# Householder steps with a two-column product ahead of the row product, a sum scaled by tau, and a grid reciprocal moved ahead of the update of A

## The chip, the cores and the metric

The kernel runs on all 8 cores of one Trainium2 chip. The time is the device time of the slowest core in microseconds (us). Each core has a tensor engine (PE in the profile), a vector engine (DVE), a scalar engine (ACT) and GpSimd (POOL). Each runs its own list of instructions in the order in which the program writes them, and they wait for each other by semaphores.

## What is computed

The reference is a small graph network on x (128, 128, 128) with one adjacency matrix adj (128, 128). Each core works on 16 of the 128 batch entries, and every core does the whole eigenvector work for itself:

```python
deg = sum(A, axis=0) + sum(A, axis=1) - diagonal(A)
L = diag(deg) - A;  L_norm = d_inv_sqrt[:, None] * L * d_inv_sqrt[None, :]
_, U = eigh(L_norm)                       # 128 x 128
agg = einsum('mn,bnd->bmd', U.T, relu(layernorm(x)))
x = x + einsum('nm,bmd->bnd', U, relu(agg @ W1 + b1) @ W2 + b2)
x = x + gnn_with_four_window_lstms(relu(layernorm(x)), adj)
```

## The kernel before

The eigenvectors come from a tridiagonalisation of the Laplacian A (N = 128) by STEPS = 126 Householder steps, one after the other, and then from a bisection on the tridiagonal matrix, inverse iteration and the products with U; after that the layers and the LSTMs. The change touches the Householder steps alone, and the diagonal and pivots that they hand on.

Step k works on the columns from w = k + 1. So its width falls from 127 to 2. The vector of the step is x_col, a column that stands behind an identity matrix in one of two tiles (ident_x). What the engines do in a step, under the names of the code:

- PE: the row product (x_col broadcast, times ident_x[:, w:N + 1]) gives in every partition the row x and, in its last column, the norm of x. A filler product keep_warm follows (warm_plan says how many columns), which writes a bank that nobody reads. Then, once A of the step before is ready, the product of A with x_col (col), the row x A (rowx), filler, the row v A (av) once V is there, filler, and in some steps small products of the setup (setup_tensor; among them one transposition of a weight block in each of the steps 40 to 67). The fp32 products run in two passes and appear as x2.
- ACT: sigma, the root of the norm, the copy x_row of the whole row product with the norm, neg_e2, inv_below, y_scaled, pab, x_row_tau, p_betas.
- DVE: beta (the sign of alpha = x[w] with sigma), the reciprocal inv_sigma, den, alpha + beta, the reciprocal tau, q_col, the sum m over rowx times x_row (tensor_tensor_reduce, two instructions), the next x_col, k_col, B, tu, the new A, and in grid_step the reciprocal of one row of the grid of pivots.
- POOL: V, ab, tx, in grid_row the next row of the grid (two instructions), in every fourth step a part of the diagonal (diag_batch), and in the steps 12 to 39 one part of a mask (mask_level).

The grid is a second recurrence that rides in the steps with a lag. Row j of the pivots is POOL's, d[j] - e2[j-1] / pivot[j-1], and needs DVE's reciprocal of row j - 1. GRID_LAG is 5: in step k POOL makes row k - 5 and DVE takes the reciprocal of row k - 5, so POOL uses in step k what DVE made in step k - 1. On POOL the order within a step is:

```python
gp.wait_ge(beta_ready, k + 1)
pool.tensor_scalar(V[:, k:k + 1], ...).then_inc(v_ready, 1)          # L459
gp.wait_ge(a_ready, k + 1)
pool.tensor_scalar(ab, ...)                                          # L461
pool.tensor_scalar(tx, ...)                                          # L464
if k >= GRID_LAG:
    grid_row(k - GRID_LAG)                  # waits for grid_recip_ready, L446 and L448
```

The profile gives line 1154 for every scalar_tensor_tensor of DVE (beta, den, q_col, x_col, k_col, B, tu, A) and line 821 for every product of PE, since helpers record them. They are told apart by tile, shape and order. Line 1320 is inv_sigma, 1325 tau, 1331 the sum m, 1248 the grid's reciprocal.

Of the kernel before, what the change touches and what calls it, by code (L numbers as in the profile page):

```python
# [25 lines left out]
N = 128  # L26
# [102 lines left out]
def build_program(nc, x, adj, W1, b1, W2, b2, Wg0, bg0, Wg1, bg1, Wih, Whh, bih, bhh, out):  # L129
    with ExitStack() as ctx:  # L130
# [40 lines left out]
        sigma, inv_below, y_scaled, den, q_col, pab, k_col, tu = (step_cols[:, i:i + 1] for i in range(8))  # L171
# [33 lines left out]
        x_rows = [tile(N + 1) for _ in range(2)]  # L205
        betas, inv_sigmas, quads, taus, signs = tile(), tile(), tile(), tile(), tile(N + 1)
# [14 lines left out]
        m_row, p_betas = sb("m_row", [N, N]), sb("p_betas", [N, N])  # L221
        inv_squares, grid_next_part = sb("inv_squares", [N, DIAG_BATCH]), sb("grid_next_part", [N, GRID])
        edge_pivots, edge_recip = sb("edge_pivots", [N, 2 * SHIFTS]), sb("edge_recip", [N, SHIFTS])
# [51 lines left out]
        dve_step = sem("dve_step")  # L275
        a_ready, x_ready, first_diag = sem("a_ready"), sem("x_ready"), sem("first_diag")
        row_psum, col_psum, av_psum = sem("row_psum"), sem("col_psum"), sem("av_psum")
        row_copied, norm_ready, inv_sigma_ready, v_ready = sem("row_copied"), sem("norm_ready"), sem("inv_sigma_ready"), sem("v_ready")
        sum_parts, tau_ready, inv_below_ready, x_parts, tu_parts, update_parts = sem("sum_parts"), sem("tau_ready"), sem("inv_below_ready"), sem("x_parts"), sem("tu_parts"), sem("update_parts")
# [82 lines left out]
        def _(gp):  # L362
# [62 lines left out]
            def diag_batch(part, first, count, batch):  # L425
                quad = quads[:, first:first + count]
                if part == 0:
                    gp.wait_ge(p_beta_ready, first + count)
                    pool.tensor_tensor(quad, m_row[:, first:first + count], p_betas[:, first:first + count], ALU.subtract).then_inc(quads_ready, 1)
                    pool.tensor_tensor(inv_squares[:, 0:count], inv_sigmas[:, first:first + count],  # L430
                                       inv_sigmas[:, first:first + count], ALU.mult).then_inc(quads_ready, 1)
                else:
                    gp.wait_ge(quads_ready, 2 * (batch + 1))
                    pool.tensor_tensor(d_row[:, first + 1:first + 1 + count], quad, inv_squares[:, 0:count], ALU.mult).then_inc(diag_ready, 1)
# [20 lines left out]
            for k in range(STEPS):  # L455
# [17 lines left out]
            gp.wait_ge(diag_ready, STEPS // DIAG_BATCH)  # L473
            shift_rows(GRID_ROWS, STEPS - 1)
            last_batch = STEPS // DIAG_BATCH
            for part in range(2):
                diag_batch(part, last_batch * DIAG_BATCH, STEPS % DIAG_BATCH, last_batch)
# [82 lines left out]
        def _(act):  # L560
# [7 lines left out]
            def setup_act(k):  # L568
# [14 lines left out]
                if k == SETUP_AT + 4:  # L583
                    act.wait_ge(setup_pe, 4)
                    A_.copy(b2_row[:, :], bank[6][:, 0:N]).then_inc(setup_step, 1)
                    A_.copy(bg1_row[:, :], bank[6][:, N:2 * N]).then_inc(setup_step, 1)
# [8 lines left out]
                if at >= 0 and at % 2 == 0 and at // 4 < N_BLOCKS // 4:  # L595
# [7 lines left out]
                    else:  # L603
                        last = A_.activation(scaled_weights[:, (m - 1) * 512 + h * 2 * N:(m - 1) * 512 + (h + 1) * 2 * N],
                                             bank[4 + m % 3][:, half], ACT.Copy, scale=w_scale)
# [7 lines left out]
            for k in range(STEPS + 1):  # L613
                w, x_row = k + 1, x_rows[k % 2]
# [8 lines left out]
                A_.activation(inv_below, below[:, w:w + 1], ACT.Copy, scale=inv_sigmas[:, k:k + 1]).then_inc(inv_below_ready, 1)  # L623
                act.wait_ge(col_psum, k + 1)
# [4 lines left out]
                act.wait_ge(tau_ready, k + 1)  # L629
# [187 lines left out]
        def _(pe):  # L817
# [25 lines left out]
            def setup_tensor(k):  # L843
                if k == RADIUS_AT + 2:
                    pe.wait_ge(radius_ready, 1)
                    mm(bank[6][:, 0:N], small[:, 22:23].to_broadcast([N, N]), ident[:, 0:N]).then_inc(radius_row, 1)
                    mm(bank[6][:, N:N + 1], ident[:, 0:1].to_broadcast([N, N]), lap[:, 0:1]).then_inc(first_diag, 1)
# [5 lines left out]
                if k == SETUP_AT + 3:  # L853
                    pe.wait_ge(setup_step, 2)
                    mm(bank[6][:, 0:N], b2_col.to_broadcast([N, N]), ident[:, 0:N]).then_inc(setup_pe, 1)
                    mm(bank[6][:, N:2 * N], bg1_col.to_broadcast([N, N]), ident[:, 0:N]).then_inc(setup_pe, 1)
# [7 lines left out]
                if 0 <= m < N_BLOCKS:  # L864
                    if m == 0:
                        pe.wait_ge(setup_step, 6)
                    if m >= 12:
# [856 lines left out]
```

## Time and profile before

| | |
|---|---|
| time, median of 3 runs | 553.22 us (551.52 to 554.55) |
| profiled execution | 552.14 us |
| span of its slowest core, first to last instruction | 550.4 us |
| Householder steps | tau of step 0 at 10.8 us, of step 125 at 289.9 us |
| busy: PE, DVE, ACT, POOL | 83%, 86%, 60%, 41% of the span |
| chain that ended last | DVE 57%, PE 25%, ACT 10% of the span |

PE is 83% busy largely by its filler: 584 filler products of 512 columns hold 178.8 of its 454.6 us. So its share does not say what it holds up.

### The profile page before, as it was taken

To read this page: it belongs to the slowest core of one execution; us is meant where nothing else is said; L and a number is where in the kernel's file an instruction comes from. 1 tells how busy PE (TensorE), PEld (TensorE's weight loads), DVE (VectorE), ACT (ScalarE), POOL (GpSimd) and SP (SyncE) were. 2 spreads that over 40 slices of the span, in tenths; PEclk is the share of its full clock that TensorE was granted. 3 is DMA by queue.
4 is the path that set the end of the run, shared out by engine and by line. 5 is a ranking of instruction groups with operands and counts; after the bars stand their busy time and mean duration, and the time that the engine had idled before them with its cause. 6 is when DMAs were issued, how large, how long until landed. Compare 5 with 4: busy or idle time off the path is not lost.

```text
span 550.4 us, 11100 instructions; the slowest of 8 cores (547.2 to 550.4 us)
## 1 busy us (share of the span) xinstructions
PE 454.6 (83%) x2591; PEld 278.9 (51%) x2591; DVE 471.3 (86%) x2884; ACT 329.9 (60%) x1369; POOL 223.0 (41%) x835
## 2 busy tenths in 40 slices
PE   8899998899999999999994620773058999999996
PEld 4555555566666565555662520363014766445564
DVE  5899999999999999999998999997996572876665
ACT  3787776677777777777772417756001256776653
POOL 4467776776677777777875100000004000000000
PEclk9999999999999999999997775756559999999999
DMA  5400000000000000000000000000000000000002
GB/s 133 124 1 2 2 1 3 0 2 2 1 2 2 1 2 2 1 3 2 2 1 2 1 0 1 2 1 1 1 1 2 0 1 0 1 0 2 1 0 76
DMA packets 6105, 5.24 MB, mean 10 GB/s; under 512 B 244, under 2 KB 5016, under 8 KB 6040
## 3 DMA queue, kind: packets, MB, share of 16 engines
q1 hardware_dynamic: 6040, 4.54, 3.1%
q8 instruction: 20, 0.33, 0.3%
q14 instruction: 45, 0.37, 0.2%
HBM read 3.49 MB, written 1.05 MB: 8 GB/s over the span
## 4 chain that ended last, share of the span: by engine, by line
DVE 57%; PE 25%; ACT 10%; issue 4%; DMA 2%; SPq 1%; POOL 0%; DVEq 0%; ACTq 0%; POOLq 0%
PE bank L821 25%; DVE work L1154 21%; DVE step_cols L1154 12%; DVE grid_recip L1248 3%; ACT step_cols L626 3%; ACT step_cols L623 3%; DVE ident_x_odd L1154 2%; DVE work L1331 2%; DMA staged<-in_L_gnn_Whh_dram 2%; DVE work L1325 2%; DVE work L1320 2%; DVE work L1417 1%; DVE work L1419 1%; DVE work L1475 1%; ACT normal_turned L702 1%
## 5 line engine op out<-in xcount | busy, mean ns | idle before, releaser
L821 PE MATMUL bank<-ones,warm_weights 128*128 128x512 f16 (+2 forms) x734 | 212.0, 364 | 22.4 <-DVE work L1154 21.3
L821 PE MATMUL bank<-work 128*128 128x1 f32 (+46 forms) x672 | 127.4, 284 | 11.5 <-DVE work L1154 3.3
L821 PEld LDWEIGHTS bank<-work 128*128 128x128 f32 x672 | 95.7, 190 | 75.6 <-DVE work L1154 39.5
L821 PEld LDWEIGHTS bank<-ones,warm_weights 128*128 128x128 f16 x734 | 82.7, 127 | 38.5 <-issue 27.6
L1154 DVE SCALAR_TENSOR_TENSOR work<-work 128x10 f32<-128x10 f32 (+6 forms) x421 | 88.2, 247 | 11.0 <-ACT work L799 10.5
L623 ACT ACTIVATE step_cols<-below,work 128x1 f32<-128x1 f32 x126 | 37.2, 295 | 35.2 <-DVE work L1320 35.2
L626 ACT ACTIVATE step_cols<-bank,ident_tiny,step_cols 128x1 f32<-128x1 f32 x126 | 44.5, 353 | 12.3 <-ACT step_cols L623 0.8
L821 PE MATMUL bank<-H,split_weights 128*128 128x256 f16 (+2 forms) x198 | 47.6, 396 | 0.0
L790 ACT ACTIVATE work<-bank,bias_cols,sign_tmp 128x256 f32<-128x256 f32 (+2 forms) x66 | 37.0, 632 | 14.2 <-PE bank L821 14.0
L446 POOL TENSOR_SCALAR grid_next_part<-grid_recip,work 128x16 f32<-128x16 f32 x120 | 43.2, 360 | 0.1
L630 ACT ACTIVATE normal_turned<-work 128x126 f32<-128x126 f32 (+62 forms) x126 | 42.8, 340 | 0.0
L459 POOL TENSOR_SCALAR work<-ident,work 128x1 f32<-128x1 f32 x63 | 23.0, 366 | 42.9 <-DVE work L1154 42.8
L1154 DVE SCALAR_TENSOR_TENSOR work<-normal_turned,step_cols,work 128x126 f32<-128x126 f32 (+62 forms) x126 | 36.3, 288 | 4.5
L617 ACT ACTIVATE step_cols<-bank 128x1 f32<-128x1 f32 x126 | 21.6, 171 | 26.3 <-PE bank L821 25.9
L459 POOL TENSOR_SCALAR work<-ident,work,ident_x_odd 128x1 f32<-128x1 f32 x63 | 23.0, 366 | 31.7 <-DVE work L1154 30.5
L464 POOL TENSOR_SCALAR late_cols<-work 128x1 f32<-128x1 f32 x126 | 34.4, 273 | 0.4 <-issue 0.4
L461 POOL TENSOR_SCALAR late_cols<-work 128x1 f32<-128x1 f32 x126 | 34.6, 274 | 0.0
L1154 DVE SCALAR_TENSOR_TENSOR work<-bank,late_cols,work 128x126 f32<-128x126 f32 (+62 forms) x126 | 34.3, 272 | 0.0
L632 ACT ACTIVATE p_betas<-bank,work 128x1 f32<-128x1 f32 x126 | 32.8, 260 | 0.7 <-DVE ident_x_odd L1154 0.4
L628 ACT ACTIVATE step_cols<-bank,late_cols 128x1 f32<-128x1 f32 x126 | 33.1, 263 | 0.0
L821 PEld LDWEIGHTS bank<-H,split_weights 128*128 128x128 f16 x198 | 20.6, 105 | 23.0 <-issue 1.0
L821 PEld LDWEIGHTS bank<-ident_x_odd,work 128*128 128x128 f32 x126 | 18.7, 188 | 25.8 <-DVE work L1154 25.8
(361 smaller groups left out, 1016.3 us busy)
## 6 DMA issues: line engine op xcount, KB each, us to landing
X<-in_x_dram SPq DMA_DIRECT2D x2, 512.0 KB, 8.9
out_dram<-X SPq DMA_DIRECT2D x4, 256.0 KB, 2.4
w<-in_L_gnn_W_dram SPq DMA_DIRECT2D x2, 64.0 KB
wg<-in_L_gnn_Wg_dram SPq DMA_DIRECT2D x2, 64.0 KB
adj_s<-in_adj_dram SPq DMA_DIRECT2D x1, 64.0 KB, 1.9
bias_rows<-in_L_gnn_b_dram SPq DMA_DIRECT2D x2, 0.5 KB
bias_rows<-in_L_gnn_bg_dram SPq DMA_DIRECT2D x2, 0.5 KB
bias_rows<-in_L_gnn_bih_dram SPq DMA_DIRECT2D x1, 8.0 KB
```

What stands on the lines that cost most here:

```text
L446: then_pool(pool.tensor_scalar(grid_next_part[:, :], grid_recip[:, :], neg_e2[:, j - 1:j], d_row[:, j:j + 1], ALU.mult, ALU.add))
L459: pool.tensor_scalar(V[:, k:k + 1], ident[:, w:w + 1], beta, x_cols[k % 2], ALU.mult, ALU.add).then_inc(v_ready, 1)
L461: pool.tensor_scalar(ab, A[:, w:w + 1], beta, None, ALU.mult).then_inc(ab_ready, 1)
L464: pool.tensor_scalar(tx, V[:, k:k + 1], tau, None, ALU.mult).then_inc(tx_ready, 1)
L623: A_.activation(inv_below, below[:, w:w + 1], ACT.Copy, scale=inv_sigmas[:, k:k + 1]).then_inc(inv_below_ready, 1)
L626: A_.activation(y_scaled, bank[2][:, 0:1], ACT.Identity, bias=ident_tiny[:, w + 1:w + 2], scale=inv_below).then_inc(x_parts, 1)
L628: A_.activation(pab, bank[2][:, 0:1], ACT.Identity, bias=ab).then_inc(tu_parts, 1)
L630: A_.activation(x_row_tau[:, w + 1:N], x_row[:, w + 1:N], ACT.Copy, scale=taus[:, k:k + 1]).then_inc(update_parts, 1)
L632: A_.activation(p_betas[:, k:k + 1], bank[1][:, w:w + 1], ACT.Copy, scale=betas[:, k:k + 1]).then_inc(p_beta_ready, 1)
L790: A_.activation(unit(gate_slot[a][gi], z), unit(bank[4 * a + gi], z), GATE_FUNC[gi], bias=bias_cols[:, c:c + 1], scale=1.0 if p == 1 else ...
L821: return T.matmul(dst, lhsT, rhs, start=kw.get("start", True), stop=kw.get("stop", True))
L1154: return D.scalar_tensor_tensor(dst, in0, scalar, in1, op0, op1)
```

## The change

- PE makes a product of two columns first, alpha and the norm (ident_x with a stride of N - w), into bank 6, and then the row without these two. ACT takes sigma from it and copies the two columns to head; then it copies the row. neg_e2 comes behind inv_below.
- DVE makes inv_sigma before beta. The sum over the row is scaled by tau within the reduction and gives tau m; for that it waits until tau, alpha + beta, the copy of the row and rowx are all there (sum_parts, four a step). q_col becomes x_below, without tau; a new product beta_tau stands between the sum and the next x_col; k_col becomes tau_k, and tu uses V in place of tx. The sum of the diagonal is divided by tau again by a product with den, in a third part of diag_batch on POOL.
- The reciprocal of the grid moves from behind the new A to a place between tu and A, and takes the row j = k - 1 - GRID_LAG, one row earlier than before. grid_row on POOL keeps its row and its wait.
- The products of the setup that used bank 6 move to bank 5, and the weight blocks turn over two banks in place of three.

```diff
             def diag_batch(part, first, count, batch):
...
                 if part == 0:
                     gp.wait_ge(p_beta_ready, first + count)
-                    pool.tensor_tensor(quad, m_row[:, first:first + count], p_betas[:, first:first + count], ALU.subtract).then_inc(quads_ready, 1)
-                    pool.tensor_tensor(inv_squares[:, 0:count], inv_sigmas[:, first:first + count],
-                                       inv_sigmas[:, first:first + count], ALU.mult).then_inc(quads_ready, 1)
+                    pool.tensor_tensor(m_part, tau_ms[:, last], dens[:, last], ALU.mult).then_inc(quads_ready, 1)
+                elif part == 1:
+                    pool.tensor_tensor(inv_square, inv_sigmas[:, last], inv_sigmas[:, last], ALU.mult).then_inc(quads_ready, 1)
+                    gp.wait_ge(quads_ready, 3 * batch + 1)
+                    pool.tensor_tensor(quad, m_part, p_betas[:, last], ALU.subtract).then_inc(quads_ready, 1)
...
-                gp.wait_ge(tau_ready, k + 1)
                 gp.wait_ge(v_ready, k + 1)
+                gp.wait_ge(sum_parts, 4 * (k + 1))
                 pool.tensor_scalar(tx, V[:, k:k + 1], tau, None, ALU.mult).then_inc(tx_ready, 1)
+                batch, part = divmod(k - DIAG_BATCH, DIAG_BATCH)
+                if batch >= 0 and part < 3:
+                    diag_batch(part, batch * DIAG_BATCH, DIAG_BATCH, batch)
                 if k >= GRID_LAG:
                     grid_row(k - GRID_LAG)
-                batch, part = divmod(k - DIAG_BATCH, DIAG_BATCH)
-                if batch >= 0 and part < 2:
-                    diag_batch(part, batch * DIAG_BATCH, DIAG_BATCH, batch)
...
-                act.wait_ge(row_psum, k + 1)
+                act.wait_ge(head_psum, k + 1)
                 if k < STEPS:
-                    A_.activation(sigma, bank[0][:, N:N + 1], ACT.Sqrt).then_inc(norm_ready, 1)
-                A_.copy(x_row[:, w:N + 1], bank[0][:, w:N + 1]).then_inc(row_copied, 1)
+                    A_.activation(sigma, bank[6][:, 1:2], ACT.Sqrt).then_inc(norm_ready, 1)
+                A_.copy(head, bank[6][:, 0:2]).then_inc(head_copied, 1)
                 if k == STEPS:
                     break
-                A_.activation(neg_e2[:, k:k + 1], bank[0][:, N:N + 1], ACT.Copy, scale=-1.0, bias=-TINY)
+                act.wait_ge(row_psum, k + 1)
+                A_.copy(x_row[:, w + 1:N], bank[0][:, w + 1:N]).then_inc(sum_parts, 1)
...
                 pe.wait_ge(x_ready, k + 1)
-                mm(bank[0][:, w:N + 1], x_col.to_broadcast([N, N]), ident_x[:, w:N + 1]).then_inc(row_psum, 1)
+                mm(bank[6][:, 0:2], x_col.to_broadcast([N, N]), ident_x[:, w:N + 1:N - w]).then_inc(head_psum, 1)
+                if k < STEPS:
+                    mm(bank[0][:, w + 1:N], x_col.to_broadcast([N, N]), ident_x[:, w + 1:N]).then_inc(row_psum, 1)
...
             def grid_step(k):
-                j = k - GRID_LAG
+                j = k - 1 - GRID_LAG
...
-                dve.wait_ge(row_copied, k + 1)
+                dve.wait_ge(norm_ready, k + 1)
+                D.reciprocal(inv_sigma, sigma).then_inc(inv_sigma_ready, 1)
+                dve.wait_ge(head_copied, k + 1)
                 stt(beta.bitcast(I32), alpha.bitcast(I32), SIGN_BIT, sigma.bitcast(I32),
                     ALU.bitwise_and, ALU.bitwise_or).then_inc(beta_ready, 1)
-                D.reciprocal(inv_sigma, sigma).then_inc(inv_sigma_ready, 1)
...
-                stt(q_col, x_cols[k % 2], tau, inv_below, ALU.mult, ALU.mult).then_inc(x_parts, 1)
-                dve.wait_ge(sum_parts, 2 * (k + 1))
-                D.tensor_tensor_reduce(scratch[:, w:N], p_rowx[:, w:N], x_row[:, w:N], 1.0, 0.0,
-                                       ALU.mult, ALU.add, m_col).then_inc(x_parts, 1)
+                D.tensor_tensor(x_below, x_cols[k % 2], inv_below, ALU.mult).then_inc(x_parts, 1)
+                dve.wait_ge(sum_parts, 4 * (k + 1))
+                D.tensor_tensor_reduce(scratch[:, w:N], p_rowx[:, w:N], x_row[:, w:N], tau, 0.0,
+                                       ALU.mult, ALU.add, tau_m).then_inc(x_parts, 1)
+                D.tensor_tensor(beta_tau, beta, tau, ALU.mult).then_inc(av_parts, 1)
                 dve.wait_ge(x_parts, 3 * (k + 1))
-                stt(x_cols[(k + 1) % 2], q_col, m_col, y_scaled, ALU.mult, ALU.subtract).then_inc(x_ready, 1)
-                dve.wait_ge(av_psum, k + 1)
-                stt(k_col, p_av[:, w:w + 1], beta, m_col, ALU.mult, ALU.add).then_inc(tu_parts, 1)
+                stt(x_cols[(k + 1) % 2], x_below, tau_m, y_scaled, ALU.mult, ALU.subtract).then_inc(x_ready, 1)
+                dve.wait_ge(av_parts, 2 * (k + 1))
+                stt(tau_k, p_av[:, w:w + 1], beta_tau, tau_m, ALU.mult, ALU.add).then_inc(tu_parts, 1)
                 dve.wait_ge(tx_ready, k + 1)
                 stt(B[:, w + 1:N], p_av[:, w + 1:N], tx, A[:, w + 1:N], ALU.mult, ALU.subtract).then_inc(update_parts, 1)
                 dve.wait_ge(tu_parts, 2 * (k + 1))
-                stt(tu, tx, k_col, pab, ALU.mult, ALU.subtract).then_inc(update_parts, 1)
+                stt(tu, V[:, k:k + 1], tau_k, pab, ALU.mult, ALU.subtract).then_inc(update_parts, 1)
+                grid_step(k)
                 dve.wait_ge(update_parts, 3 * (k + 1))
                 stt(A[:, w + 1:N], x_row_tau[:, w + 1:N], tu, B[:, w + 1:N], ALU.mult, ALU.subtract).then_inc(a_ready, 1)
-                grid_step(k)
```

## Rows read from the trace of the kernel before

**Rows 1.** The page: granted TensorE clock in 40 slices of the span.

```profile
PEclk9999999999999999999997775756559999999999
```

**Rows 2.** Line 1325 (tau, once a step) in three windows: first and last start.

```profile
L1325 DVE RECIPROCAL work<-step_cols x34: 161/164/165, 25.7 to 106.3; 128x1 f32<-128x1 f32 x34
L1325 DVE RECIPROCAL work<-step_cols x28: 161/164/165, 108.8 to 169.2; 128x1 f32<-128x1 f32 x28
L1325 DVE RECIPROCAL work<-step_cols x58: 161/164/165, 171.4 to 289.9; 128x1 f32<-128x1 f32 x58
```

**Rows 3.** Timeline, DVE over one step: start us, us, engine, line, out<-in, shapes.

```profile
202.01 0.21 DVE L1154 SCALAR_TENSOR_TENSOR step_cols<-bank,work,m_row 128x1 f32<-128x1 f32 x1
202.14 0.25 DVE L1154 SCALAR_TENSOR_TENSOR work<-bank,late_cols,work 128x44 f32<-128x44 f32 x1
202.31 0.21 DVE L1154 SCALAR_TENSOR_TENSOR step_cols<-late_cols,step_cols 128x1 f32<-128x1 f32 x1
202.55 0.26 DVE L1154 SCALAR_TENSOR_TENSOR work<-normal_turned,step_cols,work 128x44 f32<-128x44 f32 x1
202.73 0.25 DVE L1248 RECIPROCAL grid_recip<-grid_pivots 128x16 f32<-128x16 f32 x1
202.89 0.16 DVE L1154 SCALAR_TENSOR_TENSOR work<-work,step_cols 128x1 int32<-128x1 int32 x1
202.97 0.16 DVE L1320 RECIPROCAL work<-step_cols 128x1 f32<-128x1 f32 x1
203.09 0.22 DVE L1154 SCALAR_TENSOR_TENSOR step_cols<-work 128x1 f32<-128x1 f32 x1
...
203.34 0.16 DVE L1325 RECIPROCAL work<-step_cols 128x1 f32<-128x1 f32 x1
...
203.69 0.20 DVE L1331 CUSTOM_DVE_ANT_0 work<-bank,work 128x44 f32<-128x44 f32 x1
...
203.94 0.22 DVE L1154 SCALAR_TENSOR_TENSOR work<-step_cols,m_row 128x1 f32<-128x1 f32 x1
```

**Rows 4.** Timeline, POOL: the grid's two instructions and the next, then V.

```profile
199.89 0.37 POOL L446 TENSOR_SCALAR grid_next_part<-grid_recip,work 128x16 f32<-128x16 f32 x1
...
200.34 0.22 POOL L448 TENSOR_TENSOR grid_pivots<-grid_next_part,grid 128x16 f32<-128x16 f32 x1
...
200.52 0.20 POOL L434 TENSOR_TENSOR work<-work,inv_squares 128x4 f32<-128x4 f32 x1
...
203.16 0.37 POOL L459 TENSOR_SCALAR work<-ident,work,ident_x_odd 128x1 f32<-128x1 f32 x1 [0.53 <-DVE work L1154]
```

**Rows 5.** Timeline, PE: one step and the next row product.

```profile
202.21 0.36 PE L821 MATMUL bank<-ident_x_odd 128*128 128x45 f32 x2
202.39 0.61 PE L821 MATMUL bank<-ones,warm_weights 128*128 128x512 f16 x2
202.87 0.38 PE L821 MATMUL bank<-ident_x_odd,work 128*128 128x1 f32 x2
203.11 0.40 PE L821 MATMUL bank<-work,ident_x_odd 128*128 128x44 f32 x2
203.34 0.28 PE L821 MATMUL bank<-ones,warm_weights 128*128 128x256 f16 x1
203.58 0.42 PE L821 MATMUL bank<-work 128*128 128x44 f32 x2
203.83 0.61 PE L821 MATMUL bank<-ones,warm_weights 128*128 128x512 f16 x2
204.27 0.35 PE L821 MATMUL bank<-work 128*128 128x44 f32 x2
```

**Rows 6.** Timeline of a wide step (105 columns): av and B.

```profile
61.38 0.47 PE L821 MATMUL bank<-work 128*128 128x106 f32 x2
...
62.02 0.32 DVE L1154 SCALAR_TENSOR_TENSOR work<-bank,late_cols,work 128x105 f32<-128x105 f32 x1
```

**Rows 7.** Stretch table of mask_level's instructions alone: window, length, PE, PEld, POOL busy (x instructions), PEclk, DMA, GB/s.

```profile
25.00:107.50 82.50, 0.00 (x0) 0.00 (x0) 7.22 (x27) 1.00 0.01 1
```

More of the change, by code:

```diff
@@ L170, in build_program @@
         step_cols = sb("step_cols", [N, 12])
-        sigma, inv_below, y_scaled, den, q_col, pab, k_col, tu = (step_cols[:, i:i + 1] for i in range(8))
+        sigma, inv_below, y_scaled, spare_col, x_below, pab, tau_k, tu = (step_cols[:, i:i + 1] for i in range(8))
         late_cols = sb("late_cols", [N, 3])
@@ L205, in build_program @@
         x_rows = [tile(N + 1) for _ in range(2)]
+        head_cols = sb("head_cols", [N, 4])
+        heads = [head_cols[:, 2 * i:2 * i + 2] for i in range(2)]
         betas, inv_sigmas, quads, taus, signs = tile(), tile(), tile(), tile(), tile(N + 1)
@@ L461, in _ @@
                 pool.tensor_scalar(ab, A[:, w:w + 1], beta, None, ALU.mult).then_inc(ab_ready, 1)
-                gp.wait_ge(tau_ready, k + 1)
                 gp.wait_ge(v_ready, k + 1)
+                gp.wait_ge(sum_parts, 4 * (k + 1))
                 pool.tensor_scalar(tx, V[:, k:k + 1], tau, None, ALU.mult).then_inc(tx_ready, 1)
+                batch, part = divmod(k - DIAG_BATCH, DIAG_BATCH)
+                if batch >= 0 and part < 3:
+                    diag_batch(part, batch * DIAG_BATCH, DIAG_BATCH, batch)
                 if k >= GRID_LAG:
                     grid_row(k - GRID_LAG)
-                batch, part = divmod(k - DIAG_BATCH, DIAG_BATCH)
-                if batch >= 0 and part < 2:
-                    diag_batch(part, batch * DIAG_BATCH, DIAG_BATCH, batch)
                 if 0 <= k - MASKS_AT < 4 * LEVELS:
                     mask_level(*divmod(k - MASKS_AT, 4))
-            gp.wait_ge(diag_ready, STEPS // DIAG_BATCH)
+            last_batch = STEPS // DIAG_BATCH
+            diag_batch(2, (last_batch - 1) * DIAG_BATCH, DIAG_BATCH, last_batch - 1)
+            gp.wait_ge(diag_ready, last_batch)
             shift_rows(GRID_ROWS, STEPS - 1)
-            last_batch = STEPS // DIAG_BATCH
-            for part in range(2):
+            for part in range(3):
                 diag_batch(part, last_batch * DIAG_BATCH, STEPS % DIAG_BATCH, last_batch)
@@ L584, in setup_act @@
                     act.wait_ge(setup_pe, 4)
-                    A_.copy(b2_row[:, :], bank[6][:, 0:N]).then_inc(setup_step, 1)
-                    A_.copy(bg1_row[:, :], bank[6][:, N:2 * N]).then_inc(setup_step, 1)
+                    A_.copy(b2_row[:, :], bank[5][:, 0:N]).then_inc(setup_step, 1)
+                    A_.copy(bg1_row[:, :], bank[5][:, N:2 * N]).then_inc(setup_step, 1)
                 if k == SETUP_AT + 6:
@@ L1313, in _ @@
                 w, x_row = k + 1, x_rows[k % 2]
-                alpha, norm2 = x_row[:, w:w + 1], x_row[:, N:N + 1]
+                alpha, norm2 = heads[k % 2][:, 0:1], heads[k % 2][:, 1:2]
                 inv_sigma, beta = inv_sigmas[:, k:k + 1], betas[:, k:k + 1]
-                tau, m_col = taus[:, k:k + 1], m_row[:, k:k + 1]
-                dve.wait_ge(row_copied, k + 1)
+                tau, tau_m = taus[:, k:k + 1], tau_ms[:, k:k + 1]
+                den = dens[:, k:k + 1]
+                dve.wait_ge(norm_ready, k + 1)
@@ L1324, in _ @@
                 after(den_done)
-                D.reciprocal(tau, den).then_inc(tau_ready, 1)
+                D.reciprocal(tau, den).then_inc(sum_parts, 1)
                 radius_setup(k, 0)
-                dve.wait_ge(tau_ready, k + 1)
                 dve.wait_ge(inv_below_ready, k + 1)
-                stt(q_col, x_cols[k % 2], tau, inv_below, ALU.mult, ALU.mult).then_inc(x_parts, 1)
-                dve.wait_ge(sum_parts, 2 * (k + 1))
-                D.tensor_tensor_reduce(scratch[:, w:N], p_rowx[:, w:N], x_row[:, w:N], 1.0, 0.0,
-                                       ALU.mult, ALU.add, m_col).then_inc(x_parts, 1)
+                D.tensor_tensor(x_below, x_cols[k % 2], inv_below, ALU.mult).then_inc(x_parts, 1)
```

60 lines of the change are left out of this document (33 added, 27 removed).

## The prediction, made before the change was run

> **What bounds the kernel now.** I read the chain of waits first. DVE holds 57% of it, and up to 290 us it runs through the Householder steps, where every step waits for the one before. Then I took the pace of the steps by tau's line in three windows [rows 2]: steps 6 to 39 take 108.8 - 25.7 = 83.1 us, steps 40 to 67 take 171.4 - 108.8 = 62.6 us, and steps 68 to 125, with a last step of 2.0 us, 120.5 us. So these 120 steps are 266 of the profiled execution's 552.1 us. The rest is not touched but for a few instructions at the tail.
>
> Then the timeline of one step, DVE first [rows 3]. It is a loop of 2.07 us (the k_col of the next step starts 0.14 after the x_col at 203.94). Start to start: k_col to B 0.13, B to tu 0.17, tu to A 0.24, A to the grid's reciprocal 0.18, this to beta 0.16, beta to den 0.20, den to tau 0.25, tau to the sum 0.35, the sum to x_col 0.25, x_col to k_col 0.14. Only three gaps are waits: tu to A (A starts 0.03 after tu's end), beta to den (0.04 after beta's end), and tau to the sum. DVE is the bound, but the others are close behind. On PE [rows 5] a filler pair takes 0.44 (203.83 to 204.27), so after the pair of 202.39 it stands free at 202.83, 0.04 before the column product; before av it waits some 0.11. So 1.92 of 2.07 us are filled. And POOL's V ends at 203.53 [rows 4], av starts at 203.58 and ends at 204.00, and the next k_col could start at 204.08: av is behind V at once, and k_col behind av with 0.04 us to spare. What makes V later makes the step later.
>
> **The change part by part, for the step of 44 columns.**
>
> *Grid reciprocal ahead of A, on DVE.* It fills part of the gap between tu and A: 0.13 from tu (as k_col to B) and 0.16 for itself give 0.29 for 0.24, so it costs 0.05 and saves 0.16. *inv_sigma ahead of beta*: its place of 0.08 (beta to inv_sigma) comes out of a gap and into the path, 0.08 lost. *Sum scaled by tau*: q_col leaves the place between tau and the sum, 0.16 of tau and 0.04 to 0.06 for the wait stay, 0.22 for 0.35: 0.13 saved. *beta_tau* ahead of x_col: nothing if it fits behind the read of the sum, 0.08 (the place of inv_sigma) if not; I take 0.03. In all DVE's own loop becomes 0.13 shorter, 1.94 us. sigma from a two-column product comes no more than 0.1 us earlier; with DVE's queue as the bound it pays nothing more.
>
> *Grid reciprocal ahead of A, on POOL.* This is the part that decides. grid_row(k - 5) waits for the reciprocals up to row k - 6. Before, the last of them was made in step k - 1. With j = k - 1 - GRID_LAG row k - 6 is made in step k, behind k_col, B and tu, which need this step's V and av. So POOL's two grid instructions of step k start only after tu(k), and V(k + 1) is queued behind them. That closes a loop:
>
> - the reciprocal 0.25 [rows 3]; DVE to POOL 0.11 (beta ends 203.05, V starts 203.16) [rows 3, 4];
> - L446 0.37, 0.08 to L448, 0.18 to the next POOL instruction [rows 4]; here that is V, 0.37;
> - 0.05 to av, av 0.42 [rows 4, 5], 0.04 to tau_k (as beta to den);
> - tau_k to B 0.13, B to tu 0.17, tu to the next reciprocal 0.13 [rows 3].
>
> The sum is 2.30 us, against 2.07 before and 1.94 for DVE alone. V(k + 1) starts 0.25 + 0.11 + 0.45 + 0.18 = 0.99 after the reciprocal, where beta would let it start at 0.16 + 0.18 + 0.08 + 0.16 + 0.11 = 0.69: it is 0.30 late. What was late (the grid's reciprocal in DVE's queue) is gone, and POOL's queue is late instead.
>
> Unknown are three joints. The wait of L446 has never been the last one in this trace: it may cost 0.03 (tu to A) or 0.11. The reciprocal may come 0.08 after tu instead of 0.13. L448 to V may be L448's whole 0.22, and PE to DVE may be 0.10 rather than 0.04. I take the values nearest in kind, those above; the ends are 2.17 and 2.40.
>
> *Width.* In the wide step B lasts 0.32 for 0.25 and av 0.47 for 0.42 [rows 3, 5, 6]: 0.002 per column. Mean widths are about 103, 72 and 30 in the three stages, so the loop is 2.41, 2.35 and 2.27 us.
>
> *Masks.* In steps 12 to 39 a mask instruction stands behind the grid and ahead of V; before, it lay in POOL's idle time ahead of V (0.53 in rows 4). It lasts 7.22 / 27 = 0.27 [rows 7] and is waited for by POOL itself, 0.09 (as L446 to L448). That is 0.36 more in 28 steps, uncovered now.
>
> *diag_batch* gets one more instruction and comes ahead of grid_row, where POOL now waits: nothing. At the end of the steps its last parts may add 0.3.
>
> *The head product on PE.* The nearest row is the one-column product: 0.24 from it to the next [rows 5]. It lengthens PE's filled time to 2.16 us, more than 2.07, but less than 2.30: hidden by the POOL loop; without that cover it costs 0.09 a step where warm_plan is (512, 512), from step 60, and in steps 60 to 67, with a transposition on top, about 0.2. In earlier steps less filler is planned. ScalarE's extra copy and its later row copy have room (the sum waits for tau longer). The banks of the setup: nothing.
>
> A page of the Trainium skill would price the head otherwise. The row shows 0.24 us for one column [rows 5]. TensorE: Matmul & The Clock Gate (section Step-by-step: what each phase is for) says that throughput is purely the number of columns streamed, so two columns would be almost free; then PE's time stays at 1.92 and the head never binds. That matters for the rivals alone. The same page (section Architectural detail: the array is 16× 32×32, not 1× 128×128) calls GpSimd's queue a strict first-in first-out one; by that V can't pass a waiting L446, while if it could, V would be on time and the PE rival's sum would hold.
>
> *Steps 0 to 5* have no grid wait and gain q_col's 0.13 less the small losses: -0.5 us.
>
> **The sum.** Steps 68 to 125: 58 x 2.27 = 131.7, +11.2. Steps 40 to 67: 28 x 2.35 = 65.8, +3.2. Steps 6 to 39: 34 x 2.41 + 28 x 0.36 = 92.0, +8.9. With -0.5 and +0.3: +23.1, from 552.1 to 575.2. The profiled execution is 1.1 below the median of the runs, 553.2, so I forecast 576.
>
> **Rivals.**
>
> - *PE binds.* POOL's wait is hidden (say the reciprocal is seen far sooner than I think), and the head's 0.24 makes PE the bound: 58 steps x 0.09 + 8 x 0.2 = 7, nothing before step 60, and 559; if the earlier steps gain 0.05 each, 556. For it: PE has only 0.15 us free. Against: V would have to lose its 0.30 of lateness.
> - *Faster: DVE's loop is all.* If V is on time and the head is nearly free on PE (the page's rule), 120 steps gain 0.13: -16, 537. It decides once V can start within 0.69 us of the reciprocal, which the 0.99 of its own predecessors rules out unless POOL's records overstate them.
> - *The clock falls.* From 290 us on, where fewer products run, the granted clock is 0.5 to 0.7 [rows 1]; up to there it is full. Steps of 2.77 us in the mask stage leave PE idle for a third of the time. If it fell to the 1.2 GHz level there, the 1.9 us that PE fills in a step could at most double to 3.8; half of the 28 steps at that pace would add 14 x (3.8 - 2.77) = 14, and 590. Against: short waits stay between products in every step.
> - *No change:* the gains and the POOL wait cancel, 553. It takes a loop of 2.07 in narrow steps and no masks in it.
>
> **Chances and range.** The forecast 0.81, PE 0.06, faster 0.05, clock 0.05, no change 0.03. The joints' ends move 120 steps by -0.13 or +0.10, so the forecast alone runs from 560 to 588. The range 561 to 588 leaves out the faster rival, no change, the PE rival and the clock. A measurement of this kernel tells a change of about 0.5% (2.8 us) from none; on these cases: faster by more 0.06, within it 0.05, slower by more 0.89.
>
> **What would show it.** In the new profile: the narrow steps 2.2 to 2.3 us apart by tau's line, steps 12 to 39 about 2.75; POOL waiting for DVE's grid reciprocal ahead of L446, and hardly ever for beta ahead of V; V starting right behind the second grid instruction; tau_k starting right after av's end with DVE idle ahead of it. If V still waits for beta, the POOL loop is wrong. If the loop runs but a joint is off, each 0.05 us moves the time by 6 us. If PE shows no idle time in a step, the PE rival holds.

## The result and the profile after

The changed kernel takes 616.5 us (median of 4 runs, 605.93 to 619.34), the kernel before 553.88 us (4 runs). The ratio is 1.1023, 95% interval 1.0864 to 1.1181: slower by 10%, where I had forecast 4% and at most 588 us. Some executions of most kernels are slow because cores are granted a lower clock, and ratios compare the fast executions alone, medians all of them. On this kernel the cores of one run differ by up to 37 us, each at its own mean clock. So below I also give the shortest span of any core over all runs of a kernel, as a measure of the program at full clock: 546.5 us before, 579.8 us after.

Spans and mean granted clock of cores of the profiled execution after:

```profile
core 3: 595.2 us, clock 0.878
core 4: 616.2 us, clock 0.840
core 6: 597.1 us, clock 0.873
```

Its page, the clock in 40 slices and the group of POOL's first grid instruction (L446 before, L453 now), with idle time before it in the last column:

```profile
PEclk9659999999999999996555558657665999999999
L453 POOL TENSOR_SCALAR grid_next_part<-grid_recip,work 128x16 f32<-128x16 f32 x120 | 42.9, 357 | 91.5 <-DVE grid_recip L1261 91.5
```

POOL waits 91.5 us for the reciprocal; before, the same group had 0.1 us. And the clock has fallen twice on this core while the steps run, early and from about 280 us on, where [rows 1] show it full up to 290.

The pace by tau's line (now L1340) on core 3, which kept its clock up to step 114: steps 6 to 39, 40 to 67, 68 to 114, 116 to 125. These answer to [rows 2].

```profile
L1340 DVE RECIPROCAL work<-dens x34: 162/164/165, 25.9 to 116.6; 128x1 f32<-128x1 f32 x34
L1340 DVE RECIPROCAL work<-dens x28: 162/164/165, 119.3 to 185.1; 128x1 f32<-128x1 f32 x28
L1340 DVE RECIPROCAL work<-dens x47: 162/164/165, 187.4 to 296.0; 128x1 f32<-128x1 f32 x47
L1340 DVE RECIPROCAL work<-dens x10: 163/164/165, 301.2 to 332.6; 128x1 f32<-128x1 f32 x10
```

The first stage takes 119.3 - 25.9 = 93.4 us for 83.1, the second 68.1 for 62.6, the third 108.6 / 46 = 2.36 a step. In the last ten the pace is 31.4 / 9 = 3.49 a step.

One step of core 3 at full clock, timeline of DVE, POOL and PE around the loop (answers to [rows 3, 4, 5]):

```profile
224.62 0.24 DVE L1261 RECIPROCAL grid_recip<-grid_pivots 128x16 f32<-128x16 f32 x1
...
225.04 0.35 POOL L453 TENSOR_SCALAR grid_next_part<-grid_recip,work 128x16 f32<-128x16 f32 x1 [0.86 <-DVE grid_recip L1261]
...
225.48 0.22 POOL L455 TENSOR_TENSOR grid_pivots<-grid_next_part,grid 128x16 f32<-128x16 f32 x1
...
225.69 0.33 POOL L466 TENSOR_SCALAR work<-ident,work 128x1 f32<-128x1 f32 x1
...
226.08 0.42 PE L831 MATMUL bank<-work 128*128 128x43 f32 x2 [0.20 <-POOL work L466]
...
226.53 0.22 DVE L1167 SCALAR_TENSOR_TENSOR step_cols<-bank,beta_tau,tau_ms 128x1 f32<-128x1 f32 x1 [0.21 <-PE bank L831]
226.67 0.25 DVE L1167 SCALAR_TENSOR_TENSOR work<-bank,late_cols,work 128x42 f32<-128x42 f32 x1
...
226.84 0.21 DVE L1167 SCALAR_TENSOR_TENSOR step_cols<-work,step_cols 128x1 f32<-128x1 f32 x1
226.96 0.25 DVE L1261 RECIPROCAL grid_recip<-grid_pivots 128x16 f32<-128x16 f32 x1
```

This is the forecast loop, reciprocal to reciprocal in 2.34 us: V stands right behind L455, PE waits for V and DVE for av. In the slow stretches it is another loop. Two stretches of core 4, columns: stretch, length, busy us (instructions) of PE, PEld, DVE, ACT, POOL, granted clock, DMA share, GB/s.

```profile
185.00:250.00 65.00, 59.60 (x414) 44.53 (x414) 55.95 (x412) 47.41 (x251) 43.12 (x166) 1.00 0.01 2
290.00:340.00 50.00, 50.00 (x216) 39.38 (x214) 28.74 (x218) 23.47 (x127) 22.97 (x86) 0.50 0.01 1
```

At full clock PE has 5.4 us free in 65; at half clock (1.2 of 2.4 GHz) it is never free, and sets the pace. The last 21 steps of this core, at half clock, end with tau at 354.8 us:

```profile
L1340 DVE RECIPROCAL work<-dens x21: 163/164/165, 284.9 to 354.8; 128x1 f32<-128x1 f32 x21
```

From the last tau to the end this core takes 261.4 us, and the slowest core of the kernel before 260.5 (550.4 - 289.9). So the time is lost in the steps.

### The profile page after: what moved, and what is told of

Read it like the earlier page. It is cut to its first block, busy times and chain, and to the rows that moved or that the text cites. A ratio compares the mean times of both kernels' runs of the same rounds, so it can differ in the third digit from the quotient of the medians.

```text
span 616.2 us, 11762 instructions; the slowest of 8 cores (595.2 to 616.2 us)
## 1 busy us (share of the span) xinstructions
PE 509.0 (83%) x2843; PEld 354.4 (58%) x2843; DVE 479.3 (78%) x3010; ACT 348.4 (57%) x1495; POOL 226.5 (37%) x867
## 3 DMA queue, kind: packets, MB, share of 16 engines
HBM read 3.49 MB, written 1.05 MB: 7 GB/s over the span
## 4 chain that ended last, share of the span: by engine, by line
PE 46%; DVE 28%; POOL 14%; issue 6%; ACT 4%; DMA 2%; SPq 1%; POOLq 0%; DVEq 0%
PE bank L831 45%; DVE work L1167 9%; POOL work L466 5%; DVE step_cols L1167 5%; POOL grid_next_part L453 5%; POOL grid_pivots L455 3%; DVE grid_recip L1261 3%; DMA staged<-in_L_gnn_Whh_dram 2%; DVE work L1433 1%; DVE work L1435 1%; DVE work L1491 1%; ACT normal_turned L712 1%; ACT sign_scratch L668 1%; DVE work L1489 1%; DVE ln_stats L1617 1%
## 5 line engine op out<-in xcount | busy, mean ns | idle before, releaser
L831 PE MATMUL bank<-ones,warm_weights 128*128 128x512 f16 (+2 forms) x734 | 239.8, 405 | 22.4 <-DVE work L1167 21.3
L831 PEld LDWEIGHTS bank<-work 128*128 128x128 f32 x798 | 136.4, 221 | 80.1 <-POOL work L466 49.0
L831 PE MATMUL bank<-work 128*128 128x2 f32 (+40 forms) x798 | 148.2, 288 | 27.8 <-POOL work L466 23.3
L831 PEld LDWEIGHTS bank<-ones,warm_weights 128*128 128x128 f16 x734 | 91.6, 140 | 39.1 <-issue 27.9
L453 POOL TENSOR_SCALAR grid_next_part<-grid_recip,work 128x16 f32<-128x16 f32 x120 | 42.9, 357 | 91.5 <-DVE grid_recip L1261 91.5
L1345 DVE CUSTOM_DVE_ANT_0 work<-bank,work 128x127 f32<-128x127 f32 (+62 forms) x126 | 35.8, 284 | 32.1 <-PE bank L831 26.6
L831 PEld LDWEIGHTS bank<-ident_x_odd 128*128 128x128 f32 x252 | 43.9, 224 | 11.2 <-DVE ident_x_odd L1167 4.2
L1167 DVE SCALAR_TENSOR_TENSOR step_cols<-bank,beta_tau,tau_ms 128x1 f32<-128x1 f32 x126 | 27.5, 218 | 23.6 <-PE bank L831 22.0
L471 POOL TENSOR_SCALAR late_cols<-work 128x1 f32<-128x1 f32 x126 | 35.4, 281 | 26.4 <-PE bank L831 26.3
L831 PE MATMUL bank<-ident_x_odd 128*128 128x2 f32 x252 | 40.7, 272 | 0.0
L468 POOL TENSOR_SCALAR late_cols<-work 128x1 f32<-128x1 f32 x126 | 35.6, 283 | 0.0
L831 PEld LDWEIGHTS bank<-ident_x_odd,work 128*128 128x128 f32 x126 | 25.6, 223 | 15.4 <-DVE work L1167 8.8
L1167 DVE SCALAR_TENSOR_TENSOR work<-bank,late_cols,work 128x126 f32<-128x126 f32 (+62 forms) x126 | 34.5, 273 | 0.0
```

Source lines behind the costliest of these rows:

```text
L453: then_pool(pool.tensor_scalar(grid_next_part[:, :], grid_recip[:, :], neg_e2[:, j - 1:j], d_row[:, j:j + 1], ALU.mult, ALU.add))
L468: pool.tensor_scalar(ab, A[:, w:w + 1], beta, None, ALU.mult).then_inc(ab_ready, 1)
L831: return T.matmul(dst, lhsT, rhs, start=kw.get("start", True), stop=kw.get("stop", True))
L1167: return D.scalar_tensor_tensor(dst, in0, scalar, in1, op0, op1)
L1345: D.tensor_tensor_reduce(scratch[:, w:N], p_rowx[:, w:N], x_row[:, w:N], tau, 0.0, ALU.mult, ALU.add, tau_m).then_inc(x_parts, 1)
```

## The experiments

Each kernel ran beside the kernel before on its chip: e1, e2, e3 and e5 on one chip, e6 to e9 on a second, e10 to e13 on a third. There the kernel before had medians of 561.7, 561.4 and 555.3 us, and 551.8, 552.6 and 553.2 us at its fastest. The changed kernel was not run again beside them, so differences between kernels of two groups hold a difference of chips too.

**e1: grid's reciprocal back behind A.** The changed kernel with

```diff
-                j = k - 1 - GRID_LAG
+                j = k - GRID_LAG
...
-                grid_step(k)
                 dve.wait_ge(update_parts, 3 * (k + 1))
                 stt(A[:, w + 1:N], x_row_tau[:, w + 1:N], tu, B[:, w + 1:N], ALU.mult, ALU.subtract).then_inc(a_ready, 1)
+                grid_step(k)
```

> The changed kernel with the grid's reciprocal back behind the new A and back to row k - 5; head product, order of inv_sigma and beta, and scaled sum stay. Theory (POOL's loop sets the pace, and the time PE idles in it lets the granted clock fall): no POOL wait ahead of L453, narrow steps 2.10 to 2.18 us and bound by PE's own filled time, granted clock full through the steps, time 553 to 562. Rival (the head product, mostly weight loading, takes the place of activity and is what lets the clock fall): stretches of steps at 3.5 us at half clock remain, mean clock 0.84 to 0.88, time 580 or more.

Measured 589.2 us (577.7 to 598.8), shortest core 557.6. The POOL loop was gone and 22 us of the shortest core with it, but the steps went in a pattern of four, 1.98 to 2.5 us, and the clock still fell on six of eight cores late in the steps. Neither expectation foresaw the pattern. Time and clock are as the rival, the head product, would have them, but e2 and e5 below lose the clock without it.

**e2: that move alone.** The kernel before with

```diff
-                j = k - GRID_LAG
+                j = k - 1 - GRID_LAG
...
+                grid_step(k)
                 dve.wait_ge(update_parts, 3 * (k + 1))
                 stt(A[:, w + 1:N], x_row_tau[:, w + 1:N], tu, B[:, w + 1:N], ALU.mult, ALU.subtract).then_inc(a_ready, 1)
-                grid_step(k)
```

> The kernel before with only the grid's reciprocal moved ahead of A and one row earlier. Theory: the loop recip, L446, L448, V, av, k_col, B, tu runs here as well, narrow steps 2.34 us, mask steps about 2.85, about 580 at full clock; PE fills only 1.92 of 2.34 us, so the clock falls at least as often as in the changed kernel, 600 to 620 on the slowest core. Rival (head product lets the clock fall): same 2.34 us steps but full clock, 575 to 582. Second rival (the move alone does not close the loop): 545 to 556.

Measured 622.9 us (620.1 to 625.5), slower than the whole change; shortest core 610.7. All eight cores were at half clock from 275 us on. At full clock the narrow steps were 2.34, 2.34, 2.66, 2.49: the loop, and in two of four steps the diagonal's instructions, which here stand between the grid and V. So the move by itself makes the loop and loses the clock, without any head product.

**e3: 512 more columns of filler in PE's wait.** The changed kernel, in warm_plan the second group (behind rowx) in each of the four returns:

```diff
-        return (512,), (512, 256), (512, 512)
+        return (512,), (512, 512, 256), (512, 512)
...
-    return (512, 512), (256,), (512, 512)
+    return (512, 512), (512, 256), (512, 512)
```

> The changed kernel with one filler product of 512 columns more behind rowx, where PE waits 0.36 us for V. Theory (PE's idle time ahead of av lets the clock fall): the filler fits into the wait, full-clock steps stay at 2.34 us and mask steps at 2.85, the clock stays full up to 300 us, time 576 to 584 on the slowest core. Rival (clock falls for another reason, the wait is harmless): still stretches at 3.5 us or longer (more filler at half clock), 605 to 640.

Measured 588.3 us (583.9 to 595.0), shortest core 578.5. More work for PE made the kernel 28 us faster, though 4 us slower than the upper end of what I expected; two cores of its profiled execution lost 10 us behind the steps, at a granted clock of 0.81. On six of eight cores the clock was full through all of the steps and on two it fell only for 3 to 7 us, ahead of 30 us; the steps kept the changed kernel's pace: here are tau's instructions of core 0 for steps 6 to 39.

```profile
L1340 DVE RECIPROCAL work<-dens x34: 162/164/166, 24.9 to 115.7; 128x1 f32<-128x1 f32 x34
```

And a stretch of the same core late in the steps, at full clock (columns as above):

```profile
290.00:320.00 30.00, 29.98 (x211) 21.32 (x209) 25.55 (x199) 22.27 (x121) 20.46 (x79) 1.00 0.00 1
```

**e5: only the sum scaled by tau.** x_below, beta_tau, tau_k, tu from V and the diagonal in three parts; one product and one copy of the row, beta ahead of inv_sigma, grid behind A. In the step on DVE:

```diff
-                stt(q_col, x_cols[k % 2], tau, inv_below, ALU.mult, ALU.mult).then_inc(x_parts, 1)
+                D.tensor_tensor(x_below, x_cols[k % 2], inv_below, ALU.mult).then_inc(x_parts, 1)
...
-                D.tensor_tensor_reduce(scratch[:, w:N], p_rowx[:, w:N], x_row[:, w:N], 1.0, 0.0,
-                                       ALU.mult, ALU.add, m_col).then_inc(x_parts, 1)
+                D.tensor_tensor_reduce(scratch[:, w:N], p_rowx[:, w:N], x_row[:, w:N], tau, 0.0,
+                                       ALU.mult, ALU.add, tau_m).then_inc(x_parts, 1)
```

> Of the change only the sum scaled by tau (with x_below, beta_tau, tau_k, tu from V and the diagonal in three parts); one row product and one copy, beta first, grid where it was before. Theory: DVE's loop loses q_col's 0.13 us and gains 0.03 for beta_tau: 1.97 us in narrow steps if PE's 1.92 us keep up, time 540 to 546, clock full. Rival (DVE only waits for rowx or y_scaled instead): 2.05 to 2.08 us, 551 to 555. Second rival (fuller DVE is no gain since beta_tau and the third diagonal part cost it): 555 to 560.

Measured 578.5 us (572.0 to 579.2), shortest core 555.4: slower, and outside all three. Timeline of POOL, DVE and ACT of one of its long steps, core 6:

```profile
254.52 0.20 POOL L436 TENSOR_TENSOR inv_squares<-work 128x4 f32<-128x4 f32 x1
254.67 0.20 POOL L438 TENSOR_TENSOR work<-m_parts,p_betas 128x4 f32<-128x4 f32 x1
254.85 0.35 POOL L453 TENSOR_SCALAR grid_next_part<-grid_recip,work 128x16 f32<-128x16 f32 x1
255.29 0.22 POOL L455 TENSOR_TENSOR grid_pivots<-grid_next_part,grid 128x16 f32<-128x16 f32 x1
...
255.54 0.25 DVE L1257 RECIPROCAL grid_recip<-grid_pivots 128x16 f32<-128x16 f32 x1 [0.22 <-POOL grid_pivots L455]
...
256.30 0.35 ACT L634 ACTIVATE step_cols<-bank,ident_tiny,step_cols 128x1 f32<-128x1 f32 x1
...
256.47 0.08 DVE L1340 DVE_READ_ACCUMULATOR2_ANT tau_ms<- 128x1 f32 x1
...
256.68 0.22 DVE L1163 SCALAR_TENSOR_TENSOR ident_x_odd<-step_cols,tau_ms 128x1 f32<-128x1 f32 x1
```

It shows two things. Two diagonal instructions ahead of grid_row make the pivots late, and with the reciprocal behind A, DVE waits 0.22 us for them, with beta queued behind: that is the pattern of four, here and in e1. And the sum is there at 256.55, but x_col starts only at 256.68, 0.03 after y_scaled ends on ACT (256.65).

**e6: POOL's two grid instructions parted.** The kernel before with the reciprocal ahead of A (e2). On POOL the subtraction (L448) becomes grid_row_end, a step later in the place of the pair; grid_row, now the wait and L446 alone, goes to the end of the step, behind the diagonal and the masks.

```diff
-                if k >= GRID_LAG:
-                    grid_row(k - GRID_LAG)
+                grid_row_end(k - 1 - GRID_LAG)
...
+                if k >= GRID_LAG:
+                    grid_row(k - GRID_LAG)
```

> The kernel before with the grid's reciprocal ahead of A, and POOL's two grid instructions of a row parted: the first (L446) waits for the reciprocal at the end of the step, the second comes only in the next step behind V, ab and tx, with the parts of the diagonal and of the masks between them. Theory (what costs is POOL's queue ahead of V): the loop is recip 0.25, 0.17, L446 0.35, V 0.37, 0.05, av 0.42, 0.03, tau_k, B, tu 0.43, so 2.07 us in narrow steps, masks and diagonal hidden, time 548 to 556, clock full up to the last steps. Rival (the reciprocal ahead of A is itself what delays DVE): 2.3 us steps and 580 or more.

Measured 562.4 us (560.6 to 563.7), shortest core 548.6, most narrow steps 2.09 to 2.14: 60 us better than e2 with the reciprocal where e2 has it, ratio to the kernel before 1.0085 (1.0035 to 1.0135). The POOL loop went as expected. The time was 6 us above what I expected, and the full clock failed on two cores: cores 1 and 2 fell to half clock at 276 us and ended their steps at 297.4 and 296.2 us, the six others at 289.9 to 293.5.

**e7: the kernel before with 256 columns of filler fewer** behind av, in each of the four returns of warm_plan:

```diff
-    return (512, 512), (256,), (512, 512)
+    return (512, 512), (256,), (512, 256)
```

> The kernel before with 256 columns of filler fewer behind av in every step (512, 256 for 512, 512): nothing else. Theory (the kernel before lies close to the edge at which the clock falls, and PE's share of time without work decides): steps at full clock stay at 2.05 to 2.07 us, but stretches at half clock come in the narrow steps on several cores, with steps near 2.8 us, 562 to 600 on the slowest core. Rival (only a wait as in the changed kernel lets the clock fall): clock as before, 548 to 556.

Measured 563.5 us against 561.4, ratio 1.0101 (0.9968 to 1.0234), shortest core 546.1. The clock in the steps was that of the kernel before, but for short falls on two cores ahead of 125 us. So 256 columns did not bring it to an edge, as I had expected. PE's busy time by the profile hardly shows the difference: 29.55 us of 30 between 230 and 260 us (core 0), 29.66 in the kernel before (core 3).

**e8: the same parting in the changed kernel,** e6's edit of POOL's queue, with the diagonal between grid_row_end and the masks.

> The changed kernel with POOL's two grid instructions parted in the same way; head product, scaled sum and the grid's reciprocal ahead of A stay. Theory: the POOL loop is 2.07 us, PE's filled time with the head about 2.10: steps of 2.07 to 2.14 us, undisturbed cores at 552 to 560; since the head product is mostly weight loading, some cores still fall to half clock in the narrow steps, slowest core 560 to 590. Rival (the wait alone lets the clock fall): full clock, 552 to 560 on the slowest core too.

Measured 556.1 us (548.2 to 560.0) against 561.4, shortest core 540.9, less than the kernel before by 5.6 us; ratio 1.0023 (0.9922 to 1.0124). The slowest core can't tell: in the profiled execution cores 2 and 3 had a granted clock of 0.81 behind the steps and lost 10 us there. All cores had full clock through the steps, and the steps ended at 283 to 284 us, where the kernel before has 289 to 290. PE between 230 and 260 us of core 0:

```profile
230.00:260.00 30.00, 30.00 (x224) 22.57 (x224) 28.11 (x224) 25.05 (x132) 22.93 (x90) 1.00 0.01 2
```

**e9: masks ahead of grid_row,** on top of e3, where POOL waits in any case.

```diff
-                if k >= GRID_LAG:
-                    grid_row(k - GRID_LAG)
                 if 0 <= k - MASKS_AT < 4 * LEVELS:
                     mask_level(*divmod(k - MASKS_AT, 4))
+                if k >= GRID_LAG:
+                    grid_row(k - GRID_LAG)
```

> The changed kernel with 512 columns of filler more behind rowx (as the run before) and the masks of steps 12 to 39 ahead of grid_row, where POOL waits anyway. Theory: mask steps fall from 2.85 to 2.5 us, 28 x 0.27 to 0.36 is 8 to 10 us less than with the filler alone, 574 to 580. Rival (the long steps 12 to 39 come from the row statistics on DVE, not from the masks in POOL's queue): no change against it, 584 to 588.

Measured 582.1 us (576.4 to 595.1), shortest core 570.6 for 578.5. Steps 6 to 39 on core 4, which e3 had from 24.9 to 115.7:

```profile
L1340 DVE RECIPROCAL work<-dens x34: 162/164/165, 24.9 to 109.1; 128x1 f32<-128x1 f32 x34
```

90.8 against 84.2 us over 33 steps: 7 us are the masks' place in POOL's queue.

**e10: e2 with e3's filler,** the two edits together, as shown there.

> The kernel before with the grid's reciprocal ahead of A (as e2) and 512 columns of filler more behind rowx, where PE waits for V. Theory (POOL's loop is in the move alone, and PE's wait for V is what lets the clock fall in it): full clock up to 300 us, steps as in e2 at full clock (2.32 to 2.36 us, two of four near 2.5 and 2.65 by the diagonal in POOL's queue), 585 to 595 instead of 620. Rival (clock falls in any slower loop): 610 to 630.

Measured 598.5 us (597.4 to 601.0), shortest core 591.9. The narrow steps are e2's at full clock to 0.02 us and the clock was held to the end of the steps, so some 24 us of e2's 623 are the clock. It is 3.5 us above what I gave.

**e11: e1 with the diagonal behind grid_row,** its second and third part in one step.

```diff
-                batch, part = divmod(k - DIAG_BATCH, DIAG_BATCH)
-                if batch >= 0 and part < 3:
-                    diag_batch(part, batch * DIAG_BATCH, DIAG_BATCH, batch)
                 if k >= GRID_LAG:
                     grid_row(k - GRID_LAG)
+                batch, part = divmod(k - DIAG_BATCH, DIAG_BATCH)
+                if batch >= 0 and part < 2:
+                    diag_batch(part, batch * DIAG_BATCH, DIAG_BATCH, batch)
+                    if part == 1:
+                        diag_batch(2, batch * DIAG_BATCH, DIAG_BATCH, batch)
```

> The changed kernel with the grid's reciprocal back behind A (as e1) and, besides, the parts of the diagonal behind grid_row on POOL again. Theory (in e1 every fourth and third step is long because the diagonal's two instructions stand ahead of the grid's, whose pivots DVE and then V wait for): the pattern of 2.0, 2.15, 2.3, 2.5 us goes, steps of 2.00 to 2.08, no wait of PE for V and full clock; undisturbed cores at 543 to 549. Rival (the pattern is the head's or the scaled sum's): stays, 556 to 560 on undisturbed cores.

Measured 554.7 us (552.3 to 561.0) against 555.3, ratio 0.9997 (0.997 to 1.0025), shortest core 545.6 for e1's 557.6. The pattern went, steps from 80 on are 1.98 to 2.09 but for those with count_grid, and the clock held in the narrow steps on every core; on three it had fallen for 10 to 24 us ahead of 45 us.

**e12: e5 with the diagonal behind grid_row,** by e11's edit.

> Only the sum scaled by tau (as e5), with the parts of the diagonal behind grid_row again. Theory (x_col waits for y_scaled on ACT, which ends when the sum ended before, so taking q_col out of DVE's queue pays nearly nothing): steps 2.02 to 2.06 us against 2.03 to 2.07, undisturbed cores at 545 to 549, clock as before. Rival (q_col's 0.13 us was on the path and only the diagonal hid the gain): 1.94 to 1.97 us steps, undisturbed cores at 533 to 538.

Measured 553.1 us (551.5 to 554.7), ratio 0.9969 (0.995 to 0.9987), shortest core 546.0. Narrow steps are 2.03 to 2.11 us, where the kernel before has 2.00 to 2.09: leaving q_col out pays nothing in the steps.

**e13: e8 with 256 columns of filler fewer from step 60 on.**

```diff
-    return (512, 512), (256,), (512, 512)
+    return (512, 384), (256,), (512, 384)
```

> The changed kernel with POOL's two grid instructions parted (as e8) and 256 columns of filler fewer from step 60 on. Theory (PE is never idle there, so it sets the pace together with POOL's loop of about 2.03 us): steps fall from 2.04 by at most 0.03 us, undisturbed cores at 538 to 541, clock still full. Rival 1 (PE alone sets the pace): steps 1.93 to 1.96, undisturbed cores at 534 to 537. Rival 2 (less filler lets the clock fall): 3 us steps in the narrow part, 560 or more.

Measured 548.9 us (546.5 to 559.5) against 555.3: ratio 0.9891 (0.9865 to 0.9918), shortest core 539.2. This beats both kernels: 1.1% faster than before and 67.6 us below the changed one. Most narrow steps fell by 0.01 to 0.05 us, and the clock stayed full in them on every core. Three of the eight spans, with the mean clock over the whole kernel:

```profile
core 0: 541.1 us, clock 0.910
core 2: 544.8 us, clock 0.915
core 7: 540.4 us, clock 0.913
```

## Why the prediction was wrong

**POOL's loop: right.** The loop forecast as 2.30 us is 2.34. DVE to POOL took 0.18 (224.86 to 225.04), not 0.11, and L455 to V 0.21, not 0.18; V took 0.33 in this place, not 0.37. e2 shows that the move alone makes the loop, e6 and e8 that the order in POOL's queue ahead of V is the cause: with the reciprocal still ahead of A they have no 2.3 us steps.

**Masks: right in kind,** 7 us for the 10 I had summed. **The three stages** were 93.4, 68.1 and 58 steps of about 2.34 (e3's core 0: 186.6 to 320.3 and one step, 136) for 92.0, 65.8 and 131.7. The sum at full clock is some 31 us over before; I had 23. With it alone the time would have been about 584 us, inside my range. The narrow steps missed most of it: in them the loop hardly shortens (2.33 in step 109, where I took 0.002 us a column off), and steps with count_grid are longer.

**Two small steps that missed.** I wrote that DVE is the bound and took q_col's 0.13 us as saved. In the trace of before the path over ACT, inv_sigma to inv_below to y_scaled, was as long. There y_scaled is

```profile
203.55 0.35 ACT L626 ACTIVATE step_cols<-bank,ident_tiny,step_cols 128x1 f32<-128x1 f32 x1
```

and ends at 203.90, 0.04 ahead of x_col [rows 3]. e5's timeline shows x_col behind y_scaled, and e12 that nothing is gained. And a PE product of two columns and the row together took 0.36 us (224.43 to 224.79) where the row alone had 0.18 [rows 5], so the head costs 0.18, not 0.24, and not next to nothing as the faster rival took it; e11 ran steps of 1.98 us with it, below the 2.16 I gave as its floor. I had also costed diag_batch ahead of grid_row at nothing, hidden by POOL's wait. That held in the changed kernel; its cover is exactly this wait, and without it (e1, e5) it costs some 10 us of the shortest core (557.6 to 545.6, 555.4 to 546.0), which I had not priced.

**The step that failed: "The clock falls".** I gave this rival 0.05, looked for it in the mask stage alone, and argued that short waits between products keep the clock. The range ended at 588 without it. In the changed kernel each core lost the clock in stretches of its own, seven of eight late in the narrow steps, and there a half-clock step takes 3.49 us for 2.33. Core 4 was at half clock from 20 to 48 us and from 283 us to the end of the steps. Its last tau came at 354.8 us, that of e3's core 0, which has the same loop and kept its clock, at 320.3: 34.5 us of its 616.2. Since the time is that of the slowest of eight cores, every run had such a core. e3 shows it without changing the loop: 616.5 falls to 588.3. So of the 62.6 us lost, about 31 are the POOL loop with the masks and about 30 the clock. Rival "PE binds" came true only there: at half clock PE is busy 50 of 50 us.

**What stays open** is what costs the clock. It fell in the narrow steps of the changed kernel, e1, e2 and e5, on all cores or on most, in all of which PE waits for V, in every step or in two of four. It held there in e3, e8, e9, e10, e11, e12 and e13, and in e6 on six cores of eight. The head product is not the cause: e2 and e5 lost the clock without it, e8, e11 and e13 kept it with it. By PE's busy time two kernels stand crosswise. This is e5, core 4, in one stretch before the fall and one after it:

```profile
230.00:260.00 30.00, 28.43 (x180) 16.84 (x178) 28.02 (x210) 21.13 (x111) 21.94 (x83) 1.00 0.01 2
...
275.00:290.00 15.00, 15.00 (x65) 11.54 (x64) 10.83 (x75) 7.94 (x40) 7.89 (x31) 0.50 0.01 2
```

And this is e10, core 4, where it held:

```profile
230.00:260.00 30.00, 27.93 (x174) 16.68 (x172) 24.51 (x174) 19.68 (x100) 18.12 (x69) 1.00 0.01 1
```

The one with less busy time at full clock (27.93 of 30 us against 28.43) held it, with more filler among its products; and within e5 itself cores 0 and 6, whose PE was as busy (28.43 and 28.45), kept the clock to the end of the steps. So busy time alone does not order them, and e7, with 256 columns fewer and no such wait, held it as well as the kernel before.

Nor is a wait for V in every step, or in two of four, needed. These are cores 2 and 3 of e6 in one stretch, and then both in a later one:

```profile
255.00:270.00 15.00, 14.92 (x94) 8.67 (x94) 13.47 (x102) 11.18 (x57) 10.11 (x40) 1.00 0.00 1
255.00:270.00 15.00, 14.92 (x94) 8.68 (x95) 13.48 (x102) 11.20 (x57) 10.13 (x40) 1.00 0.00 1
...
281.00:290.00 9.00, 9.00 (x39) 6.81 (x40) 5.68 (x42) 4.49 (x24) 4.48 (x19) 0.50 0.00 0
281.00:290.00 9.00, 8.94 (x59) 5.44 (x57) 8.06 (x61) 6.72 (x35) 6.44 (x25) 1.00 0.00 0
```

From 270 to 276 us PE was busy 5.67 of 6 us on both. So PE had hardly a gap on either, both ran at the same pace, and only core 2 fell. No run parts the length of the wait from the share of filler. Nor is the chip ruled out as part of it: e1, e2 and e5, which lost the clock on most cores, shared one chip, and their partners that held it (e11, e10, e12) ran on another; e3 held it on the first.

## What to carry to other kernels

When an instruction of a recurrence is moved on one engine, follow the other engine's half of the recurrence to what is queued behind its wait: POOL's grid pair was off the path as long as it used the reciprocal of the step before, and parting the pair gave back 60 us in e6 against e2, the clock's part included. Ask of each wait that a change adds on PE, however short, whether the clock survives it, and price that at the half-clock pace of the step on the slowest core; a filler product in the wait is a cheap trial of it. e6 shows that a kernel without such a wait can lose the clock too. Work that is hidden "where the engine waits anyway" must be priced for the day that wait is removed.

## What the runs showed of the hardware

- At half clock PE was busy without a gap for 50 us (core 4, 290 to 340 us, 50.00 of 50.00) and the clock stayed at 0.50.
- The fall is each core's own: in one execution of the changed kernel the spans ran from 595.2 to 616.2 us with clocks of 0.878 to 0.840; in e3, with the filler, six cores lay within 5.5 us.
- There is a granted clock between the two levels. Behind the steps cores 4 and 5 of e3, 2 and 3 of e7 and 2 and 3 of e8 had 0.81, and from the last tau to the end they took 268 to 270 us, all other cores of all kernels 257 to 263. Cores 4 and 0 of e3:

```profile
520.00:560.00 40.00, 40.00 (x189) 19.97 (x188) 24.57 (x49) 23.98 (x44) 0.00 (x0) 0.81 0.00 1
520.00:560.00 40.00, 40.00 (x215) 21.99 (x214) 26.11 (x58) 25.04 (x50) 0.00 (x0) 1.00 0.00 1
```

- DVE to POOL took 0.18 us when it was the reciprocal of 16 columns that POOL waited for, and 0.11 behind beta.
- POOL's V took 0.33 us when it followed another POOL instruction at once, 0.37 after a wait.
